# Counting edges on one core: the first sum behind unit 1, the diagonal in four instructions, the short total moved by VectorE

## What was changed

The first sum of a block is taken behind unit 1 instead of unit 0, by TensorE and in ScalarE's order of moves. The short total is moved by VectorE, behind chunk 2 of the block, under a semaphore of its own; ScalarE keeps three total moves a block. GpSimd adds the diagonal in four instructions of 125x125 instead of one of 125x375 and one of 125x125, and waits for both movers. The other branch of the program, for wide inputs, is not run here.

```diff
@@ -421,7 +421,7 @@
     by_act = [n for n in range(UNITS) if n not in BY_DVE]
     acts = lambda n: sum(i <= n for i in by_act)
 
-    SUMS = {0: (2, True), 3: (3, True), 6: (0, False), 9: (1, False)}
+    SUMS = {1: (2, True), 3: (3, True), 6: (0, False), 9: (1, False)}
     BY_ACT = len(by_act)
 
     with ExitStack() as ctx:
...
@@ -460,13 +460,13 @@
             def _(pool):
                 with pool.Fori(0, NB) as i:
 
-                    pool.wait_ge(moved, 4 * i + 7)
-
-                    own = stage[0:P, bass.ds(i % STAGES, 1), :, bass.ds(i, 1), 0:P].rearrange("p a r h d -> p (a r h) d")
-                    pool.tensor_tensor(own, own, K.ident16[0:P, 0:P].unsqueeze(1).to_broadcast([P, R, P]), ALU.add
-                                       ).then_inc(diag, 1)
-                    own = total[0:P, bass.ds(i % 2, 1), bass.ds(i, 1), 0:P].rearrange("p a h d -> p (a h) d")
-                    pool.tensor_tensor(own, own, K.ident16[0:P, 0:P].unsqueeze(1), ALU.add).then_inc(diag, 1)
+                    pool.wait_ge(moved, 3 * i + 5)
+                    pool.wait_ge(moved_v, i + 2)
+
+                    for own in [stage[0:P, bass.ds(i % STAGES, 1), r, bass.ds(i, 1), 0:P] for r in range(R)] + \
+                            [total[0:P, bass.ds(i % 2, 1), bass.ds(i, 1), 0:P]]:
+                        own = own.rearrange("p a h d -> p (a h) d")
+                        pool.tensor_tensor(own, own, K.ident16[0:P, 0:P].unsqueeze(1), ALU.add).then_inc(diag, 1)
                 pool.wait_ge(Q.mx, 2)
                 pool.partition_all_reduce(Q.gmax[:, 1], Q.gmax[:, 0], P, bass.bass_isa.ReduceOp.max).then_inc(Q.mxr, 1)
 
@@ -479,6 +479,12 @@
                     v.tensor_copy(out, got).then_inc(taken_v, 1)
 
                 wide = v.value_load(K.wide[0:1, 0:1], min_val=0, max_val=1)
+                def move_short_total(i):
+
+                    v.wait_ge(summed, 4 * i + 2)
+                    out, got = total_move(bass.ds((i + 1) % 2, 1), 3)
+                    v.tensor_copy(out, got).then_inc(moved_v, 1)
+
                 with v.If(wide < 1):
                     with v.Fori(0, NB) as i:
                         for c, (g0, g1) in enumerate(CHUNKS):
@@ -495,6 +501,8 @@
                                             .to_broadcast(shape), ALU.is_equal).then_inc(hot, 1)
                             if c == 0:
                                 move_last(i)
+                            if c == 2:
+                                move_short_total(i)
                 with v.Else():
                     def wide_bank(i, k):
 
@@ -512,9 +520,15 @@
 
                     with v.Fori(0, NB) as i:
                         move_last(i)
-                        with v.Fori(0, BANKS) as k:
+                        with v.Fori(0, 8) as k:
+                            wide_bank(i, k)
+                        move_short_total(i)
+                        with v.Fori(8, BANKS) as k:
                             wide_bank(i, k)
                 move_last(NB)
+                v.wait_ge(summed, 4 * NB + 2)
+                out, got = total_move(slice((NB + 1) % 2, (NB + 1) % 2 + 1), 3)
+                v.tensor_copy(out, got).then_inc(moved_v, 1)
                 link = Chain(v, Q.own)
                 v.wait_ge(still, 1)
                 Q.factors(v, link, projected=True)
@@ -541,7 +555,10 @@
                         pe.wait_ge(taken_a, BY_ACT * i + BY_ACT + acts(3 * c + 2))
                     slot = (i + STAGES - 1) % STAGES if before else i % STAGES
 
-                    pe.wait_ge(moved, 4 * i + n + 1)
+                    if n == 2:
+                        pe.wait_ge(moved_v, i + 1)
+                    else:
+                        pe.wait_ge(moved, 3 * i + {0: 1, 1: 2, 3: 3}[n])
                     for part in range(2 if c < 3 else 1):
                         for r in range(R):
                             ins = pe.matmul(K.ps[0:P, 6 + part, 0:BANKW], K.ident16[0:P, 0:P],
@@ -611,7 +628,8 @@
                     w = min(500, N - 500 * m)
                     if m == 6:
 
-                        pe.wait_ge(moved, 4 * NB + 3)
+                        pe.wait_ge(moved, 3 * NB + 2)
+                        pe.wait_ge(moved_v, NB + 1)
                     pe.matmul(K.ps[0:P, m, 0:w], K.wext[:, 0, D + 1:D + 2].to_broadcast([D, P]),
                               K.zT[:, 500 * m:500 * m + w], start=True, stop=True).then_inc(Q.adp, 1)
 
@@ -635,10 +653,9 @@
                             act.wait_ge(counted, UNITS * i + UNITS + n + 1)
                             out, got = unit_move(bass.ds(i % STAGES, 1), n)
                             act.activation(out, got, ACT.Copy).then_inc(taken_a, 1)
-                        if n in SUMS:
+                        if n in SUMS and SUMS[n][0] != 3:
                             move_total(i, list(SUMS).index(n), *SUMS[n])
                 move_total(NB, 0, 2, True)
-                move_total(NB, 1, 3, True)
                 Q.exp_of_sources(act)
                 for m in range(7):
                     n = min(4, NB - 4 * m)
@@ -653,7 +670,7 @@
             def _(sp):
                 sp.sem_inc(stored, 64 * STAGES)
                 with sp.Fori(0, NB) as i:
-                    sp.wait_ge(diag, 2 * i + 2)
+                    sp.wait_ge(diag, 4 * i + 4)
 
                     sp.wait_ge(stored, 64 * i + 64 * STAGES)
                     for r in range(R):
```

More of the change, by code:

```diff
@@ L435, in count_edges @@
         col_wide = K.col_room[:, 0:SLOTS * BANKW].rearrange("p (s c) -> p s c", c=BANKW)
-        (hot, counted, taken_a, taken_v, summed, diag, wide_hot, wide_used, moved, still) = (
+        (hot, counted, taken_a, taken_v, summed, diag, wide_hot, wide_used, moved, moved_v, still) = (
             S("count_" + n) for n in ("hot", "counted", "takena", "takenv", "summed", "diag",
-                                      "wide_hot", "wide_used", "moved", "still"))
+                                      "wide_hot", "wide_used", "moved", "movedv", "still"))
         stored = K.stored
```

## The program it belongs to

```python
# layer 0, three times: attention over the edges into each node
h = z @ W[l]
e = jax.nn.leaky_relu((h @ a_src[l])[src] + (h @ a_dst[l])[dst], SLOPE)
m = jax.lax.stop_gradient(jax.ops.segment_max(e, dst, num_segments=N))
p = jnp.exp(e - m[dst])
s = jax.ops.segment_sum(p, dst, num_segments=N)
alpha = p / s[dst]
z = jax.ops.segment_sum(alpha[:, None] * h[src], dst, num_segments=N) + b[l]
...
# layer 1, two convolutions
out = jax.ops.segment_sum(msg, dst, num_segments=N)
...
# layer 2, for each of three edge types r
mask = jnp.concatenate([edge_type == r, jnp.ones((N,), dtype=bool)])
score = jnp.where(mask[:, None], score, NEG)
...
# layer 3
ssum = jax.ops.segment_sum(score, A, num_segments=n)
```

## Where the time went without the edit

| what | us |
|---|---|
| time, median of 3 runs (2433.99 to 2434.66) | 2434.0 |
| profiled execution, and its span | 2434.16, 2432.2 |
| stretch 66 to 392 (counting): busy ScalarE | 285.1 |
| the same: VectorE | 271.7 |
| the same: TensorE | 258.8 |
| the same: GpSimd | 104.6 |
| ScalarE idle ahead of total moves (L629), released by a sum on TensorE (28 times) | 31.4 |
| ScalarE idle ahead of total moves, released by the store of a total (12 times) | 6.8 |

### Its profile

The page is one execution under the profiler, slowest core; times in us unless marked ns, Lnnn a source line. Parts: engine busy times, 40 slices in busy tenths (PEclk is TensorE's granted clock), DMA queues, the critical chain, the costliest instruction groups (busy, mean ns, idle before and its releaser), DMA issues. The chain is left out here.

```text
span 2432.2 us, 84872 instructions
## 1 busy us (share of the span) xinstructions
PE 1994.4 (82%) x34484; PEld 1809.0 (74%) x34484; DVE 1931.5 (79%) x3432; ACT 1692.9 (70%) x2494; POOL 185.2 (8%) x116
## 2 busy tenths in 40 slices
PE   5788885997997996789668999889998899969745
PEld 5555554996997996668658999689996899959723
DVE  7788885887887887333489999899998999966854
ACT  6799995666666665020079999799997999837622
POOL 3133330000000000000010000000000000002500
PEclk9899997998998998899889999999999999989968
DMA  5266666442442440637333332233322333125201
GB/s 123 112 266 269 269 269 238 129 135 68 132 129 78 125 134 14 217 121 229 109 98 98 105 93 84 68 96 97 105 72 77 92 93 105 31 95 163 81 0 27
DMA packets 179031, 294.75 MB, mean 121 GB/s; under 512 B 6022, under 2 KB 158778, under 8 KB 178750
## 3 DMA queue, kind: packets, MB, share of 16 engines
q1 hardware_dynamic: 178138, 289.07, 36.2%
q0 software_dynamic: 624, 1.66, 0.2%
HBM read 206.04 MB, written 84.47 MB: 119 GB/s over the span
## 5 line engine op out<-in xcount | busy, mean ns | idle before, releaser
L1400 ACT ACTIVATE relmsk<-relad,relthr 125x625 bf16 (+1 forms) x1080 | 770.9, 809 | 19.2 <-DVE relsel L1457 18.6
L1607 PE MATMUL ps<-relmv,relsel 125*128 125x66 f16 x15000 | 735.2, 196 | 33.1 <-DVE relsel L1457 30.9
L1607 PEld LDWEIGHTS ps<-relmv,relsel 125*128 125x128 f16 x15000 | 683.4, 100 | 50.4 <-DVE relsel L1457 31.9
L1611 PE MATMUL ps<-relmv,relct 125*128 125x132 f16 x3750 | 543.9, 229 | 4.3 <-issue 4.3
L1457 DVE TENSOR_TENSOR relsel<-relmsk,relct 125x1920 f16<-125x1920 bf16 (+1 forms) x375 | 422.5, 1127 | 12.4 <-ACT relmsk L1400 12.4
L1452 DVE SCALAR_TENSOR_TENSOR relsel<-relad,relthr,relct 125x625 f16<-125x625 f16 (+1 forms) x420 | 357.9, 861 | 7.8 <-DVE relnum L1486 5.5
L1611 PEld LDWEIGHTS ps<-relmv,relct 125*128 125x128 f16 x3750 | 246.4, 99 | 5.0 <-issue 5.0
L637 ACT ACTIVATE stage<-ps 125x900 f32 x250 | 215.7, 949 | 7.3 <-PE ps L576 7.2
L576 PE MATMUL ps<-col_room,lo_room 125*128 125x150 bf16 x1575 | 143.4, 233 | 36.5 <-ACT stage L637 28.9
L576 PEld LDWEIGHTS ps<-col_room,lo_room 125*128 125x128 bf16 x1575 | 111.8, 98 | 76.2 <-ACT stage L637 60.9
L1728 PE MATMUL ps<-parts,ct 125*128 125x128 f16 x2500 | 150.5, 222 | 15.4 <-issue 12.7
(11 more groups left out here) (498 smaller groups left out, 2848.3 us busy)
## 6 DMA issues: line engine op xcount, KB each, us to landing
counts<-stage SPq DMA_DIRECT2D x75, 800.0 KB, 4.8
ct<-counts_all SPq DMA_DIRECT2D x75, 800.0 KB, 4.7
relct<-counts SPq DMA_DIRECT2D x75, 800.0 KB, 5.0
counts_all<-total SPq DMA_DIRECT2D x25, 800.0 KB, 7.1
stage<-counts_all SPq DMA_DIRECT2D x25, 800.0 KB, 4.7
g1ct<-counts_all SPq DMA_DIRECT2D x25, 800.0 KB, 4.7
g2ct<-counts_all SPq DMA_DIRECT2D x25, 800.0 KB, 4.6
relad<-ad_rows SPq DMA_DIRECT2D x12, 1250.0 KB
```

What stands on the lines that cost most here:

```text
L1400: act.activation(msk[:, s % 5, n, :, 0:P], ad[:, bass.ds(g % 2, 1), h] .rearrange("p a (b d) -> p (a b) d", d=PAD)[:, :, 0:P], ACT.Relu, b ...
L1607: pe.matmul(K.ps[:, b, 2 * h * F:2 * (h + 1) * F], sel[:, s % 5, h, b], vs[:, (h * 2 + p) * 2 * F:(h * 2 + p + 1) * 2 * F], start=False, s ...
L1611: ins = pe.matmul(K.ps[:, b, 0:2 * HF].rearrange("p (h a f) -> p h a f", h=H, a=2)[:, :, 1], ct[0:P, s // 5, b, s % 5], vs[:, (4 + p) * HF ...
```

## Forecast, written ahead of the run

Counting was taken as bound nearly equally by ScalarE's moves, VectorE's one-hot factors and the loop through the total's two buffers. The loop's 0.85 us a block over 23 blocks added 20 us, giving 2453 us, range 2413 to 2466.

## Measured

New time over old: 1.0142, so slower.

The changed kernel took 2470.4 us (median of 4 runs, 2465.9 to 2470.9) and the kernel before 2434.3 us: a ratio of 1.0142 with a 95% interval of 1.0130 to 1.0154. It is slower by some 36 us. In the profiled executions the span grew from 2432.2 to 2464.0 us, 31.8 us, and nearly all of it lies in counting: the first seven-bank copy of the next stage (`lo_room` from `ps`) begins at 429.7 us and not at 398.8 us, 30.9 us later.

A forecast was written before the change was run, and what follows sets the result against it.

The forecast's parts named there:

- a late store of the total: Counting: diagonal ends about 1.7 us later, the total's store with it; 0.85 us a block, 20 us over 23 blocks.
- The diagonal waits for all of them: GpSimd's additions in counting wait until VectorE has run chunks 3, 4, 5 and 0 without a gap; about 1.7 us later.
- The loop through the total's store: Counting: short total, GpSimd's diagonal, store, third total move two blocks later; already bites in 12 blocks, 6.8 us.
- It waits some 0.75 us and moves for about 0.6 us: VectorE ahead of chunk 3 waits some 0.75 us for the short sum, then moves the short total in about 0.6 us.
- The way to the other side: Small additions slip between VectorE's instructions, loop stays loose; VectorE sets 11.4 us blocks, about 2412 us; faster: chance 0.30.
- What ScalarE was to gain: ScalarE in counting loses the short move and much of 31.4 us of sum waits; about 1 us a block if alone.

## Review

### Why the prediction was wrong in size and in its mechanism

The forecast was 2453 us, slower by 19 us; measured were 2470.4 us, outside its range of 2413 to 2466 us. The side was right by luck: the loss that was forecast, a late store of the total, did not come, and another took its place.

**The main cause.** The short total's move on VectorE makes VectorE the engine that sets the block, and TensorE, left waiting for chunk 3, loses its clock in more than half of the blocks. With that move put back on ScalarE, and all else as changed, the kernel took 2441.6 us instead of 2470.4: 29 of the 36 us. Neither the wait that goes with the move nor the additions beside VectorE are to blame by themselves: with VectorE waiting for the same sum at the same place, its instructions lengthened by the additions as much, but ScalarE moving the total, the kernel took 2432.7 us.

**How large its parts are.** Before, VectorE idled only ahead of the eleventh unit, whose move is the CAST to `stage`. From one such move to the next, 206.64 to 218.88 us, a block took 12.24 us, 1.52 us of them idle, which leaves 10.72 us of VectorE's run. The move at its start:

```profile
206.64 0.62 DVE L479 CAST stage<-ps 125x450 f32 x1 [1.67 <-PE ps L576]
```

Now the run gets 0.55 us for the move, 0.79 us of waiting for the short sum, and 0.88 us by which GpSimd's additions lengthen four of VectorE's instructions: 10.72 + 0.55 + 0.79 + 0.88 = 12.94 us. The idle time is used up, and the block is 0.6 us longer than the 12.31 us it took before, the mean of blocks of 12.24 and 12.38 us; blocks at full clock measured 12.95 us. With the wait alone, and the move on ScalarE, the same sum is 10.72 + 0.50 + 0.90 = 12.12 us, which is what its blocks measured: that still fits. In the other blocks of the changed kernel, of about 14.1 us, the sum behind TensorE's 2.25 us wait ran at half clock. With TensorE kept at work in that wait its clock stayed at 0.99, all blocks from the fifth on came to 12.8 us, and the kernel took 2453.4 us: the clock is worth some 17 us, perhaps more, since that kernel has one early wait of 5.6 us for a store where the changed one has 1.1 us. Of the remaining 19 us against the kernel before, some 10 us are the 21 later blocks, 12.8 us long and not 12.31 us; where the rest lies was not separated.

**"The diagonal waits for all of them,"** for chunks 3, 4, 5 and 0, is the step that failed. It took from one block before that an addition on GpSimd makes no headway while VectorE streams, and so it put the diagonal 1.7 us later, the store with it, and half of that on each block. In the changed kernel the additions began 0.46 us into chunk 3 and were done 4.3 us later; ScalarE waited 1.1 us in all for stores. What held before held in most blocks for an addition that begins in the middle of a run: 4.20 us for the wide one. Behind VectorE's pause for the short sum the same wide addition took 1.24 us. The trace before had the other case too: early in counting, the wide addition twice got in at once, the second time 7.5 us into a run without a gap:

```profile
97.35 1.25 POOL L466 TENSOR_TENSOR stage<-stage,ident 125x375 f16 x1 [3.20 <-ACT total L629]
97.77 1.78 DVE L493 TENSOR_TENSOR col_room<-iota_pair,window_col 125x1800 bf16<-125x1800 f16 x1
```

**The loop through the total's store** was real, but belonged to another kernel. With the short total on ScalarE, the first sum moved and four additions, ScalarE waited 30.5 us for stores in place of 6.8 us. The pause that comes with the short move loosens that loop again: with the pause alone added to that kernel the waits were 6.2 us.

**"It waits some 0.75 us and moves for about 0.6 us,"** said of VectorE and the short sum, was right: mostly 0.64 to 0.80 us, and 0.63 us.

**The way to the other side,** additions that slip in and blocks of 11.4 us, had the mechanism and missed the price. It counted the slipped-in additions as free, and left out the wait for the short sum that it had priced itself: 0.88 and 0.79 us a block. Its sum also took 12.37 us, a block from one diagonal addition to the next, less 1.52 us of idle time from a block of 12.24 us. With 10.72 us of run and 0.55 us for the move it would have begun at 11.27 us, and the two prices make the 12.94 us above.

**What ScalarE was to gain** did not come through. Its waits for sums ahead of total moves were 31.4 us and are 32.8 us, since unit 6 and the sum behind it come late; with the short total back on ScalarE they were 11.6 us.

**TensorE's clock** was no term of the sum. It was 0.99 in the middle of counting, TensorE waited 1.8 us in all for VectorE's chunks there, and the forecast did not ask what a longer wait would do to it.

The Trainium skill, page "SBUF — State Buffer", section "Who interferes with whom", says that the port pair which VectorE and GpSimd share goes to whoever issues first: "Issue order, not op shape, decides who blocks." The trace agrees in that the same wide addition ran both ways: begun behind the pause, it took 1.24 us and VectorE's next instruction 1.79 us instead of 1.09; begun in a run it took 4.20 us in most blocks. There it stayed blocked over several of VectorE's instructions, not over one alone.

### What to carry to other kernels

Before work is moved to an engine with idle time, add up that engine's whole block with the work, the wait in front of it and what a neighbour's work beside it will take; 1.52 us of idle time did not hold 2.2 us. Ask next which engine will wait for it, and whether that is TensorE: a wait of 2.25 us cost up to 1.1 us more in the matmuls behind it. And an addition's delay read from one place in a stream is not its delay at another place: look at every block of the trace.

### What the runs showed of the hardware that was not expected

Every addition on GpSimd in these kernels that began within 1.3 us of the end of a pause of VectorE got in between its instructions; small ones lengthened each by some 0.22 us, a wide one lengthened one by 0.70 us. One that began in the middle of a run of back-to-back instructions mostly got nothing until the run ended (4.48 and 5.28 us for three small ones). But the pause is not the whole rule: at 97.35 us of the kernel before, shown above, the wide addition began 7.5 us into a run and took 1.25 us. What decides it stays open. A wait of 0.50 us put into VectorE's order, with no work, made a kernel some 7 us faster, with 24 us less of waiting for stores. Behind waits of TensorE that were 2.25 us long each, the granted clock was at 0.50 in one block and at 1.00 in the next; why the blocks differ was not tried.
